# A graph-attention layer on one core: the last stage joins attention's block, and its first block of rows starts inside attention's last step

## The chip, the cores and the metric

One core of one Trainium2 chip runs the whole kernel in one launch. The metric is the device time of one execution in microseconds; a median of several runs is given. TensorE (PE) multiplies matrices and turns tiles, VectorE (DVE) and ScalarE (ACT) work elementwise, GpSimd (POOL) makes masks, SyncE (SP) issues the transfers. Each engine works through its own list of instructions in order; semaphores make one wait for another.

## The reference

One layer of masked attention over 4096 nodes of 256 features, in float32, then a feed-forward net (256 to 1024 and back), each with a layer norm:

```
mask = adj + eye(n)                              # n = 4096
q, k, v = (h @ W.T + b) for each of the three    # 8 heads of 32
scores = where(mask == 0, -1e9, q @ k.T / sqrt(32))
ctx = softmax(scores) @ v                        # by head, then n x 256
h1 = layer_norm(h + ctx @ Wo.T + bo) * g1 + s1
ff = relu(h1 @ W1.T + b1) @ W2.T + b2
h2 = layer_norm(h1 + ff) * g2 + s2
```

## The kernel before

A front part projects keys, queries and values. Attention then runs 128 units; a unit is one head of two tiles of 128 query rows (4 heads of one group, 16 pairs of tiles, 2 groups). Per unit TensorE makes the scores of both tiles in four parts (`score`, L628) into the two-bank PSUM tiles `score_ps`, VectorE adds the mask and finds the maximum (L769), ScalarE takes exponents (L742), TensorE turns them 128 by 128 in fills of four transposes (`turn`, L664) into four PSUM banks `turn_ps`, used in a ring, ScalarE copies three of four fills (L730) and VectorE the fourth (L792), and TensorE weighs the values (`weigh`, L680). VectorE copies the result (`copy_ctx`, L813), TensorE turns it (`turn_sums`, L694), VectorE adds it into the context rows (`add_tiles`, L823) and, behind a pair's fourth head, divides by the sums of exponents (`normalize`, L835); SyncE stores the pair (`store_pair`, L550) to `ctx_dram`. The order on each engine is written out by hand: step v does unit v's turns and weighing and unit v+1's scores, so the last steps have no scores any more, and `turn_sums` of unit v stands in step v+1.

The last stage is a program block of its own behind attention's: no engine enters it before all have ended the first, and SyncE ends with the wait for the last store. It goes over 8 blocks of 512 rows. For each, TensorE turns the context rows (`turn_ctx`, L951), an engine copies them to `ctx_t` (ScalarE, `ctx_copy`, L1023), TensorE projects them (`project`, L961: 16 matmuls), VectorE adds bias and residual and normalizes (`ln1`, L1069 to L1108, with the square root by ScalarE, `root`, L1035), TensorE turns the result (`turn_h1`, L970), ScalarE copies it (`h1_copy`, L1030), TensorE does `up` (L980) and `down` (L991) with ScalarE's relu between (L1052), and VectorE normalizes again (`ln2`). TensorE's order is by hand here too:

```
turn_ctx(0, 0, True); project(0); turn_ctx(1, 1, False); project(1); turn_h1(0, 0)
step b:  turn_ctx(b + 1); up(b); project(b + 1); down(b); turn_h1(b + 1)
         (step 0 without turn_ctx and project; the last without all for b + 1)
```

Weights, rows of biases and gains, and blocks 0 and 1 of context and residual are loaded while attention's last units run (SyncE, L584 to L599), into the memory where the keys were (`k_stack`), which those units no longer read. The last stage's other tiles (`ctx_t`, `h1`, `h1_t`, `hidden`, `pre`, `final` and small ones) take the memory that attention's own tiles had.

Of the kernel before, what the change touches and what calls it, by code (L numbers as in the profile page):

```python
# [5 lines left out]
def build_gnn_layer(nc, x, x_cols_dram, adj, Wq, bq, Wk, bk, Wv, bv, Wo, bo, W1, b1, W2, b2,  # L6
# [56 lines left out]
    with whole:  # L63
# [7 lines left out]
        with ExitStack() as shared:  # L71


            sb, _, _ = allocators(shared)
            wo_cols = sb("wo_cols", [P, KB, D])
            w1_cols = sb("w1_cols", [P, KB, FF])
            w2_cols = sb("w2_cols", [P, FB, D])
            rows_of = {k: sb(f"row_{k}", [P, D]) for k in row_names}
            ctx_in_sb = [sb(f"ctx_in_sb{i}", [P, SUB, D]) for i in range(2)]
            x_in_sb = [sb(f"x_in_sb{i}", [P, SUB, D]) for i in range(2)]  # L80
            b1_cols = sb("b1_cols", [P, FB])
        sb, bank, sem = allocators(whole)
# [53 lines left out]
        with ExitStack() as stage:  # L136
# [378 lines left out]

            block = stage.enter_context(nc.Block())

            @block.sync
            def _(sp):
# [81 lines left out]
                for i in range(2):  # L601
                    sp.wait_ge(ctx_stored[i], 16 * TILES * GROUPS // 2)

# [7 lines left out]
            def _(pe):  # L611
# [88 lines left out]
                for v in range(UNITS + 1):  # L700
# [15 lines left out]
                    weigh(v)  # L716

            @block.scalar
            def _(act):
# [27 lines left out]
                for v in range(UNITS):  # L747
# [10 lines left out]
                    exponent(v + 1, 0, 0)  # L758

            @block.vector  # L760
            def _(dve):
# [78 lines left out]
                for v in range(UNITS + 2):  # L840
# [20 lines left out]
        with ExitStack() as stage:  # L861
            sb, bank, sem = allocators(stage)
            ctx_t = sb("ctx_t", [P, KB, BANK])
            h1 = [sb(f"h1_{i}", [P, SUB, D]) for i in range(2)]
            h1_t = [sb(f"h1_t{i}", [P, KB, BANK]) for i in range(2)]
            hidden = sb("hidden", [P, FB, BANK])
            pre = [sb(f"pre{i}", [P, SUB, D]) for i in range(2)]
            stats = [sb(f"stats{i}", [P, SUB, 6]) for i in range(2)]
            mean_var = [sb(f"mean_var{i}", [P, SUB, 2]) for i in range(2)]
            var_eps = [sb(f"var_eps{i}", [P, SUB]) for i in range(2)]  # L870
            idle = sb("idle", [P, 1])
            std = [sb(f"std{i}", [P, SUB]) for i in range(2)]
            std_inv = [sb(f"std_inv{i}", [P, SUB]) for i in range(2)]
            newton = [sb(f"newton{i}", [P, SUB]) for i in range(2)]
            final = [sb(f"final{i}", [P, SUB, D]) for i in range(2)]
# [5 lines left out]
            ctx_turned = sem("ctx_turned")  # L881
            ctx_copied = sem("ctx_copied_c")
            h1_turned = sem("h1_turned")
            h1_copied = sem("h1_copied")
            wo_done = sem("wo_done")
            wo_read = sem("wo_read")
            h1_ready = sem("h1_ready")
            up_done = sem("up_done")
            up_read = sem("up_read")
            down_done = sem("down_done")  # L890
            down_read = sem("down_read")
            ln_step = sem("ln_step")
            std_ready = sem("std_ready")
            final_ready = sem("final_ready")
            out_stored = [sem(f"out_stored{i}") for i in range(2)]
            PAIRS = BLOCKS // 2

            block = stage.enter_context(nc.Block())

            @block.sync  # L900
            def _(sp):
                def load(b, par):
                    sp.wait_ge(wo_read, 2 * b - 2)
                    sp.dma_start(ctx_in_sb[par][:, :, :], token_block(ctx_dram, b)).then_inc(ctx_in[par], 16)
                    sp.dma_start(x_in_sb[par][:, :, :], token_block(x, b)).then_inc(xr_in[par], 16)

                def store(b, par):
                    sp.wait_ge(final_ready, b + 1)
                    sp.dma_start(token_block(out, b), final[par][:, :, :]).then_inc(out_stored[par], 16)


                for i in range(PAIRS - 1):
                    for par in range(2):
                        load(2 * i + 2 + par, par)
                        store(2 * i + par, par)
                for par in range(2):
                    store(BLOCKS - 2 + par, par)
                for par in range(2):
                    sp.wait_ge(out_stored[par], 16 * PAIRS)

            NORM = 17

            def ln1_before(b):
                return NORM * (2 * b - 1)

            def ln2_before(b, last_block):
                return NORM * (2 * b + (1 if last_block else 2))

            def blockwise(eng, step):

                for b in range(3):
                    step(b, b % 2, b == 0, False)
                for i in range((BLOCKS - 4) // 2):
                    for j in range(2):
                        step(2 * i + 3 + j, (3 + j) % 2, False, False)
                step(BLOCKS - 1, 1, False, True)

            @block.tensor  # L940
            def _(pe):
                pe.wait_ge(wts_in, 48)

                def turn_ctx(b, par, first):

                    pe.wait_ge(ctx_in[par], 8 * (b - par) + 16)
                    for c in range(KB):
                        if not first:
                            pe.wait_ge(wo_read, 2 * b)
                        for s in range(SUB):  # L950
                            last = nc.tensor.transpose(wo_ps[c][:, s * P:(s + 1) * P],  # L951
                                                       ctx_in_sb[par][:, s, c * P:(c + 1) * P], ident[:, :])
                        last.then_inc(ctx_turned, 1)

                def project(b):

                    pe.wait_ge(ctx_copied, 2 * b + 2)
                    for k in range(2):
                        for s in range(2):
                            for c in range(KB):  # L960
                                last = nc.tensor.matmul(wo_ps[k][:, s * D:(s + 1) * D],  # L961
                                                        ctx_t[:, c, (2 * k + s) * P:(2 * k + s + 1) * P],
                                                        wo_cols[:, c, :], start=(c == 0), stop=(c == KB - 1))
                        last.then_inc(wo_done, 1)

                def turn_h1(b, par):
                    pe.wait_ge(h1_ready, b + 1)
                    for c in range(KB):
                        for s in range(SUB):
                            last = nc.tensor.transpose(turn_ps[c][:, s * P:(s + 1) * P],  # L970
                                                       h1[par][:, s, c * P:(c + 1) * P], ident[:, :])
                        last.then_inc(h1_turned, 1)

                def up(b, par, first):
                    pe.wait_ge(h1_copied, 2 * b + 2)
                    for m in range(FB):
                        if not (first and m < 2):
                            pe.wait_ge(up_read, FB * b + m - 1)
                        for c in range(KB):
                            last = nc.tensor.matmul(up_ps[m % 2][:, :], w1_cols[:, c, m * P:(m + 1) * P],  # L980
                                                    h1_t[par][:, c, :], start=(c == 0), stop=(c == KB - 1))
                        last.then_inc(up_done, 1)

                def down(b, first):
                    pe.wait_ge(up_read, FB * b + FB)
                    for k in range(2):
                        if not first:
                            pe.wait_ge(down_read, 2 * b)
                        for s in range(2):
                            for m in range(FB):  # L990
                                last = nc.tensor.matmul(down_ps[k][:, s * D:(s + 1) * D],  # L991
                                                        hidden[:, m, (2 * k + s) * P:(2 * k + s + 1) * P],
                                                        w2_cols[:, m, :], start=(m == 0), stop=(m == FB - 1))
                        last.then_inc(down_done, 1)
# [171 lines left out]
```

## Time and profile before

| | us |
|---|---|
| median of 3 runs | 2292.86 (2291.06 to 2293.85) |
| the profiled execution | 2294.39 |
| its span, first to last instruction | 2292.6 |
| TensorE busy in it | 2249.2 |
| first `up` of the last stage starts | 2025.48 |

The span is the time from the first to the last instruction of the profiled execution; 1.8 us of its time lie around it. All starts are counted from the beginning of the span. Line numbers (L664) are those of the kernel before. In the timeline a row is a run of like instructions of one engine; the number in brackets is the idle time of the engine ahead of it and what ended it. The granted clock is TensorE's, 1.00 at 2.4 GHz and 0.50 at 1.2 GHz.

### The profile page before, as it was taken

The page shows a single profiled execution, that of the slowest core. Times are in us where ns is not written, and L with a number is a line of the kernel's source. Part 1 is how long each engine was busy: PE and PEld are TensorE (multiplying, and loading weights), DVE is VectorE, ACT ScalarE, POOL GpSimd, SP SyncE. Part 2 cuts the span into 40 slices and gives each one's busy share as a digit, 9 for nine tenths or more (in the row PEclk, how much of TensorE's full clock was granted, in tenths as well). Part 3 has the DMA queues.
Part 4 walks back from the last instruction along what each step waited for, and adds up shares of the span by engine and source line. Part 5 has one row for each costly group of instructions (what it writes and reads, how often), then busy time and mean ns, then how long its engine had stood idle before and what let it go on. Part 6 is the DMA issues. An engine that isn't in the chain of part 4 may idle for free. (4 is left out here: it accounts for less than half of the span.)

```text
span 2292.6 us, 50408 instructions
## 1 busy us (share of the span) xinstructions
PE 2249.2 (98%) x19968; PEld 1768.7 (77%) x19968; DVE 1862.3 (81%) x3776; ACT 1924.0 (84%) x2724; POOL 1009.8 (44%) x592
## 2 busy tenths in 40 slices
PE   8999999999999999999899999999999999989997
PEld 4688888888888888888788888888888888757665
DVE  4688888988888889888788888889888888645544
ACT  5499999999999999999899999999999999821221
POOL 6175555555555555553755555555555552000000
PEclk9999999999999999999999999999999999999999
DMA  9642322232222223266332323223222331301110
GB/s 310 217 116 84 87 80 81 80 86 82 83 82 85 82 81 86 85 154 168 107 87 86 86 86 86 80 82 86 82 82 82 86 84 29 96 20 55 56 37 19
DMA packets 152279, 208.80 MB, mean 91 GB/s; under 512 B 16880, under 2 KB 77296, under 8 KB 151280
## 3 DMA queue, kind: packets, MB, share of 16 engines
q1 hardware_dynamic: 151120, 201.39, 30.8%
q0 software_dynamic: 928, 4.19, 0.5%
q8 instruction: 161, 2.64, 0.5%
q14 instruction: 70, 0.57, 0.1%
HBM read 178.26 MB, written 23.07 MB: 88 GB/s over the span
## 5 line engine op out<-in xcount | busy, mean ns | idle before, releaser
L118 POOL TENSOR_SCALAR mask<-adj_part 128x512 bf16<-128x512 int32 x504 | 967.3, 1925 | 890.1 <-DMA adj_part<-in_adj 793.4
L769 DVE CUSTOM_DVE_ANT_0 exps<-score_ps,mask 128x1024 f32<-128x1024 f32 x1024 | 1220.8, 1220 | 49.5 <-PE score_ps L628 27.3
L742 ACT ACTIVATE exps<-exps,neg_max 128x2048 f32<-128x2048 f32 x512 | 1020.6, 1998 | 3.3 <-DVE neg_max L780 3.3
L664 PEld LDWEIGHTS turn_ps<-ident,exps 128*128 128x128 f32 x8192 | 919.1, 140 | 55.1 <-ACT exps L742 2.3
L664 PE MATMUL turn_ps<-ident,exps 128*128 128x128 f32 x8192 | 958.4, 273 | 2.8 <-ACT turned_sb L730 2.5
L730 ACT ACTIVATE turned_sb<-turn_ps 128x512 f32<-128x512 f32 x1536 | 831.0, 597 | 86.5 <-PE turn_ps L664 74.5
L628 PE MATMUL score_ps<-k_stack,q_stack 128*128 128x512 f32 x2048 | 612.3, 420 | 8.1 <-DVE part_max L769 8.1
L680 PE MATMUL turn_ps<-turned_sb,v_sb 128*32 128x256 f32 x8192 | 468.6, 381 | 0.0
L628 PEld LDWEIGHTS score_ps<-k_stack,q_stack 128*128 128x128 f32 x2048 | 336.9, 189 | 124.1 <-issue 54.1
L680 PEld LDWEIGHTS turn_ps<-turned_sb,v_sb 128*32 128x32 f32 x8192 | 253.1, 110 | 175.4 <-issue 21.1
L792 DVE COPY turned_sb<-turn_ps 128x512 f32<-128x512 f32 x512 | 351.2, 686 | 8.4 <-PE turn_ps L664 8.4
L813 DVE COPY ctx_cols<-turn_ps 128x256 f32<-128x256 f32 x128 | 54.3, 424 | 173.2 <-PE turn_ps L680 173.2
L991 PE MATMUL down_ps<-w_cols,hidden 128*128 128x256 f32 x512 | 112.0, 379 | 1.6 <-ACT hidden L1052 1.6
L980 PE MATMUL up_ps<-h_t,w_cols 128*128 128x512 f32 x256 | 112.0, 595 | 1.5 <-ACT h_t L1030 1.5
L991 PEld LDWEIGHTS down_ps<-w_cols,hidden 128*128 128x128 f32 x512 | 97.1, 190 | 16.3 <-ACT hidden L1052 3.2
L1052 ACT ACTIVATE hidden<-up_ps,b_cols 128x512 f32<-128x512 f32 x64 | 44.0, 687 | 67.7 <-PE up_ps L980 67.7
L742 ACT ACTIVATION_READ_ACCUMULATOR exps<-exps,neg_max 128x1 f32 x512 | 97.9, 191 | 0.0
L980 PEld LDWEIGHTS up_ps<-h_t,w_cols 128*128 128x128 f32 x256 | 48.0, 190 | 60.0 <-issue 57.4
L769 DVE DVE_READ_ACCUMULATOR2_ANT part_max<- 128x1 f32 x1024 | 84.7, 83 | 0.0
L1030 ACT ACTIVATE h_t<-c_turn_ps 128x512 f32<-128x512 f32 x16 | 8.7, 595 | 81.4 <-PE c_turn_ps L970 81.4
L369 PE MATMUL turn_ps<-exps,w_cols 128*128 128x512 f32 x128 | 62.5, 642 | 11.1 <-DMA exps<-in_x_T 6.3
L1069 DVE TENSOR_TENSOR pre<-wo_ps,row_bo 128x256 f32<-128x256 f32 x32 | 12.0, 415 | 60.9 <-PE wo_ps L961 60.8
(57 smaller groups left out, 666.2 us busy)
## 6 DMA issues: line engine op xcount, KB each, us to landing
adj_part<-in_adj SPq DMA_DIRECT2D x496, 256.0 KB, 2.8
q_stack<-q_halves SPq DMA_DIRECT2D x256, 64.0 KB, 2.4
q_halves<-turned_sb SPq DMA_DIRECT2D x16, 512.0 KB, 4.5
k_stack<-k_halves SPq DMA_DIRECT2D x16, 512.0 KB, 10.7
exps<-in_x_T SPq DMA_DIRECT2D x8, 512.0 KB, 12.5
k_stack<-exps SPq DMA_DIRECT2D x32, 128.0 KB, 4.3
k_halves<-turned_sb SPq DMA_DIRECT2D x8, 512.0 KB, 5.3
ctx_rows<-ctx_rows_sb SPq DMA_DIRECT2D x64, 64.0 KB, 2.6
```

The source lines that it names most:

```text
L118: nc.gpsimd.tensor_scalar(mask[buf][:, c * CONV:(c + 1) * CONV], adj_part[c % 2][:, :], 0.0, MASKED, ALU.is_equal, ALU.mult).then_inc(adj_ ...
L369: last = nc.tensor.matmul(turn_ps[n % TURN_BANKS][:, :], w_cols[w][:, c, f * P:(f + 1) * P], x_cols[b][:, c, :], start=(c == 0), stop=(c = ...
L628: last = nc.tensor.matmul(score_ps[s][:, c * BANK:(c + 1) * BANK], q_stack[pair_buf + s][:, h, :], k_stack[h][:, k * WIDE + c * BANK:k * W ...
L664: last = nc.tensor.transpose(bank_of(v, FILLS * k + f)[:, j * P:(j + 1) * P], part[:, kt * P:(kt + 1) * P], ident[:, :])
L680: last = nc.tensor.matmul(bank_of(v, WEIGHED_FILL)[j * DK:(j + 1) * DK, 0:PAIRED * P], v_sb[:, head, c * SUB + j, :], turned_sb[c][:, j, : ...
L730: nc.scalar.activation(turned_sb[c][:, :, s, :], bank_of(v, FILLS * k + f)[:, :].rearrange("p (j n) -> p j n", j=SUB), ACT.Copy).then_inc( ...
L742: nc.scalar.activation(exps[s][:, cols], exps[s][:, cols], ACT.Exp, bias=neg_max[:, b, s:s + 1], scale=1.0, accum_out=half_sums[:, b, half ...
L769: nc.vector.tensor_tensor_reduce(out=exps[s][:, part_of(u, k)], in0=score_ps[s][:, :], in1=mask[u // GROUP % 2 * PAIRED + s][:, k * WIDE:( ...
L792: nc.vector.tensor_copy(turned_sb[c][:, :, s, :], bank_of(v, FILLS * k + BY_DVE)[:, :].rearrange("p (j n) -> p j n", j=SUB)).then_inc(dve_ ...
L813: nc.vector.tensor_copy(ctx_cols[:, :], bank_of(v, WEIGHED_FILL)[:, 0:PAIRED * P]).then_inc(ctx_copied, 1)
L980: last = nc.tensor.matmul(up_ps[m % 2][:, :], w1_cols[:, c, m * P:(m + 1) * P], h1_t[par][:, c, :], start=(c == 0), stop=(c == KB - 1))
L991: last = nc.tensor.matmul(down_ps[k][:, s * D:(s + 1) * D], hidden[:, m, (2 * k + s) * P:(2 * k + s + 1) * P], w2_cols[:, m, :], start=(m ...
```

## The change

The last stage has no program block of its own any more. Its functions are made in attention's stage, and attention's block calls them behind, and partly inside, its last step (`LAST` = unit 127).

- Its tiles are now laid out behind the weights and rows that were already in the memory of keys, queries and masks.
- Its eight PSUM banks are attention's: `wo_ps` and `c_turn_ps` are the halves of the two score tiles, `up_ps` and `down_ps` the four ring banks. So the first turn of context waits for the last masking, and the first `up` and `down` for the last two `add_tiles`.
- TensorE does block 0's `turn_ctx` ahead of unit 127's turns and its `project` between that unit's fifth and sixth fill; `turn_ctx(1)` and `turn_h1(0)` stand behind weighing, then the last `turn_sums`, then `project(1)`, then the steps.
- VectorE, not ScalarE, copies the turned context of blocks 0 and 1. It does `ln1(0)` behind its last copy of exponents, ahead of the last two `add_tiles`, the last `copy_ctx` and the last `normalize`.
- ScalarE does the root and `h1_copy` of block 0 behind its last copy. SyncE's list is the same in one piece.

```diff
@@ PSUM of the last stage
-            turn_ps = [bank(f"c_turn_ps{i}") for i in range(2)]
-            wo_ps = [bank(f"wo_ps{i}") for i in range(2)]
-            up_ps = [bank(f"up_ps{i}") for i in range(2)]
-            down_ps = [bank(f"down_ps{i}") for i in range(2)]
+            wo_ps = [score_ps[0][:, i * BANK:(i + 1) * BANK] for i in range(2)]
+            c_turn_ps = [score_ps[1][:, i * BANK:(i + 1) * BANK] for i in range(2)]
+            LAST = UNITS - 1
+            up_ps = [bank_of(LAST, WEIGHED_FILL - 2), bank_of(LAST, SUMS_FILL)]
+            down_ps = [bank_of(LAST, WEIGHED_FILL), bank_of(UNITS, SUMS_FILL)]
@@ new waits
                 def turn_ctx(b, par, first):
                     pe.wait_ge(ctx_in[par], 8 * (b - par) + 16)
+                    if first:
+                        pe.wait_ge(masked, PASSES * UNITS)
...
                         if not (first and m < 2):
                             pe.wait_ge(up_read, FB * b + m - 1)
+                        elif m == 1:
+                            pe.wait_ge(summed, LAST)
...
                         if not first:
                             pe.wait_ge(down_read, 2 * b)
+                        elif k == 1:
+                            pe.wait_ge(summed, UNITS)
@@ TensorE
-                for v in range(UNITS + 1):
+                for v in range(LAST):
...
-                turn_ctx(0, 0, True)
-                project(0)
-                turn_ctx(1, 1, False)
-                project(1)
-                turn_h1(0, 0)
+                turn_ctx, project, turn_h1, back_step = back_tensor(pe)
+                pe.wait_ge(wts_in, 48)
+                turn_ctx(0, 0, True)
+                turn(LAST, 0, 0, 1, 2, 3)
+                turn(LAST, 1, 0)
+                project(0)
+                turn(LAST, 1, 1, 2, 3)
+                turn(LAST, 2, 0, 1, 2, 3)
+                turn(LAST, 3, 0, 1, 2, 3)
+                turn_sums(LAST)
+                weigh(LAST)
+                turn_ctx(1, 1, False)
+                turn_h1(0, 0)
+                turn_sums(UNITS)
+                project(1)
+                blockwise(pe, back_step)
@@ ScalarE
-                ctx_copy(0, True)
-                act.wait_ge(rows_in, 16 * (len(row_names) + 1))
-                ctx_copy(1, False)
-                root(0, 0)
-                h1_copy(0, 0, True)
+                act.wait_ge(rows_in, 16 * (len(row_names) + 1))
+                root(0, 0)
+                h1_copy(0, 0, True)
@@ VectorE
+                def ctx_copy(b):
+                    for c in range(KB):
+                        dve.wait_ge(c_ctx_turned, 2 * b + c + 1)
+                        if b > 0:
+                            dve.wait_ge(wo_done, 2 * b)
+                        nc.vector.tensor_copy(ctx_t[:, c, :], wo_ps[c][:, :]).then_inc(c_ctx_copied, 1)
...
-                for v in range(UNITS + 2):
+                for v in range(LAST):
...
+                add_tiles(LAST - 2)
+                normalize(LAST - 2)
+                add_sums(LAST - 1)
+                copy_ctx(LAST - 1)
+                ctx_copy(0)
+                copy(LAST, 0)
+                invert_sums(LAST - 1)
+                copy(LAST, 1)
+                copy(LAST, 2)
+                copy(LAST, 3)
+                dve.wait_ge(rows_in, 16 * (len(row_names) + 1))
+                ln1(0, 0, True)
+                ctx_copy(1)
+                add_tiles(LAST - 1)
+                normalize(LAST - 1)
+                add_sums(LAST)
+                copy_ctx(LAST)
+                invert_sums(LAST)
+                add_tiles(LAST)
+                normalize(LAST)
+                blockwise(dve, back_step)
                 ln2(BLOCKS - 1, 1, False, True)
```

## Rows read from the trace of the kernel before

**Rows 1.** The page, part 1: busy us (share of the span) and instructions of TensorE.

```profile
PE 2249.2 (98%) x19968; PEld 1768.7 (77%) x19968; DVE 1862.3 (81%) x3776; ACT 1924.0 (84%) x2724; POOL 1009.8 (44%) x592
```

**Rows 2.** The chain of waits, late part: start us, us, what.

```profile
2024.34 1.09 ACT h_t L1030 x2
...
2025.48 14.02 PE up_ps L980 x32
...
2069.95 3.45 PE wo_ps L961 x16
```

**Rows 3.** Timeline, loads and attention's last step: start, us, engine, line, tiles, idle before.

```profile
1969.58 1.82 SPq L599 DMA_DIRECT2D b_cols<-in_L_gnn_b  x1
...
1983.09 1.21 DVE L769 CUSTOM_DVE_ANT_0 exps<-score_ps,mask 128x1024 f32<-128x1024 f32 x1
...
1988.37 0.66 PE L664 MATMUL turn_ps<-ident,exps 128*128 128x128 f32 x4
...
1989.28 1.53 PE L664 MATMUL turn_ps<-ident,exps 128*128 128x128 f32 x12 [0.26 <-ACT exps L742]
...
1991.75 2.45 PE L664 MATMUL turn_ps<-ident,exps 128*128 128x128 f32 x20 [0.94 <-ACT turned_sb L730]
...
1995.01 2.07 ACT L730 ACTIVATE turned_sb<-turn_ps 128x512 f32<-128x512 f32 x4
...
1995.76 3.25 PE L664 MATMUL turn_ps<-ident,exps 128*128 128x128 f32 x28 [1.56 <-ACT turned_sb L730]
...
1998.61 0.69 DVE L792 COPY turned_sb<-turn_ps 128x512 f32<-128x512 f32 x1 [1.06 <-PE turn_ps L664]
...
1999.16 3.66 PE L680 MATMUL turn_ps<-turned_sb,v_sb 128*32 128x256 f32 x64
...
1999.27 0.42 DVE L823 TENSOR_REDUCE ctx_rows_sb<-turn_ps 128x64 f32<-128x256 f32 x1
```

**Rows 4.** Timeline, from attention's last copy to the first projection of the last stage.

```profile
2002.89 0.42 DVE L813 COPY ctx_cols<-turn_ps 128x256 f32<-128x256 f32 x1 [3.13 <-PE turn_ps L680]
...
2003.37 0.44 PE L694 MATMUL turn_ps<-ident,ctx_cols 128*128 128x128 f32 x2 [0.55 <-DVE ctx_cols L813]
...
2004.75 0.81 SPq L550 DMA_DIRECT2D ctx_rows<-ctx_rows_sb  x2
...
2007.44 1.71 PE L951 MATMUL wo_ps<-ident,ctx_in_sb 128*128 128x128 f32 x8 [3.64 <-PEq L136]
...
2009.84 6.02 PE L961 MATMUL wo_ps<-wo_cols,ctx_t 128*128 128x256 f32 x16 [0.69 <-ACT ctx_t L1023]
```

**Rows 5.** Timeline, the first layer norm of the last stage, and beside it.

```profile
2013.75 0.76 DVE L1069 TENSOR_TENSOR pre<-wo_ps,row_bo 128x256 f32<-128x256 f32 x2 [9.03 <-PE wo_ps L961]
...
2016.71 0.69 DVE L1073 TENSOR_TENSOR pre<-pre,x_in_sb 128x512 f32<-128x512 f32 x1
...
2019.37 1.28 ACT L1035 ACT_TABLE_LOAD   x1
...
2019.41 3.72 PE L961 MATMUL wo_ps<-wo_cols,ctx_t 128*128 128x256 f32 x16 [0.79 <-ACT ctx_t L1023]
...
2020.90 0.18 DVE L1092 RECIPROCAL std_inv<-std 128x4 f32<-128x4 f32 x1 [0.52 <-ACT std L1035]
...
2021.91 1.67 DVE L1108 SCALAR_TENSOR_TENSOR h<-pre,std_inv,row_s 128x256 f32<-128x256 f32 x4
```

**Rows 6.** Stretches around the seam: length, busy per engine, granted clock (PEclk), DMA.

```profile
2004.00:2007.00 3.00, 0.00 (x0) 0.00 (x0) 0.69 (x2) 0.00 (x0) 0.00 (x0) 1.00 0.15 44
...
2007.00:2008.00 1.00, 0.56 (x4) 0.59 (x5) 0.00 (x0) 0.00 (x0) 0.00 (x0) 0.85 0.00 0
...
2008.00:2014.00 6.00, 5.31 (x16) 4.10 (x15) 0.25 (x1) 1.20 (x2) 0.00 (x0) 0.50 0.00 0
...
2014.00:2015.00 1.00, 1.00 (x5) 0.86 (x4) 0.97 (x3) 0.00 (x0) 0.00 (x0) 0.74 0.00 0
...
2015.00:2017.00 2.00, 0.86 (x4) 0.40 (x3) 1.93 (x6) 0.00 (x0) 0.00 (x0) 1.00 0.00 0
```

More of the change, by code:

```diff
@@ new lines, in build_gnn_layer, with ln1_before, ln2_before, blockwise @@
+            down_ps = [bank_of(LAST, WEIGHED_FILL), bank_of(UNITS, SUMS_FILL)]
+            NORM = 17
+            def ln1_before(b):
+                return NORM * (2 * b - 1)
+            def ln2_before(b, last_block):
+                return NORM * (2 * b + (1 if last_block else 2))
+            def blockwise(eng, step):
+                for b in range(3):
+                    step(b, b % 2, b == 0, False)
+                for i in range((BLOCKS - 4) // 2):
+                    for j in range(2):
+                        step(2 * i + 3 + j, (3 + j) % 2, False, False)
+                step(BLOCKS - 1, 1, False, True)
@@ new lines, in back_scalar, with h1_copy, root, step @@
+            def back_scalar(act):
+                def ctx_copy(b):
+                    for c in range(KB):
+                        act.wait_ge(c_ctx_turned, 2 * b + c + 1)
+                        act.wait_ge(wo_done, 2 * b)
+                        nc.scalar.activation(ctx_t[:, c, :], wo_ps[c][:, :], ACT.Copy).then_inc(c_ctx_copied, 1)
+                def h1_copy(b, par, early):
+                    for c in range(KB):
+                        act.wait_ge(h1_turned, 2 * b + c + 1)
+                        if not early:
+                            act.wait_ge(up_done, FB * (b - 1))
+                        nc.scalar.activation(h1_t[par][:, c, :], c_turn_ps[c][:, :], ACT.Copy).then_inc(h1_copied, 1)
+                def root(w, before):
+                    act.wait_ge(ln_step, before + 11)
+                    nc.scalar.activation(std[w][:, :], var_eps[w][:, :], ACT.Sqrt).then_inc(std_ready, 1)
+                def step(b, par, first, last):
+                    if not (first or last):
+                        ctx_copy(b + 1)
+                    for m in range(FB):
+                        if m == 2 and not first:
+                            root(1, ln2_before(b - 1, False))
+                        act.wait_ge(up_done, FB * b + m + 1)
+                        if not first:
+                            act.wait_ge(down_done, 2 * b)
+                        nc.scalar.activation(hidden[:, m, :], up_ps[m % 2][:, :], ACT.Relu,
+                                             bias=b1_cols[:, m:m + 1]).then_inc(up_read, 1)
+                    if not last:
+                        root(0, ln1_before(b + 1))
+                        h1_copy(b + 1, 1 - par, first)
+                return root, h1_copy, step
@@ L1138, in _ @@
-                blockwise(dve, step)
+                ctx_copy(1)
[7 more added lines that the diff above has]
+                blockwise(dve, back_step)
                 ln2(BLOCKS - 1, 1, False, True)
```

391 lines of the change are left out of this document (173 added, 218 removed).

## The prediction

> **What bounds the kernel now.** I read the page's busy shares first: TensorE is busy 98% of the span [rows 1], so nothing that shortens another engine inside attention's steady steps matters, and this change doesn't touch those steps. What it can move is the seam between attention and the last stage, so I read the chain of waits next. From 2025.48 us on, where the first `up` of the last stage starts, it is TensorE nearly without a gap, through blocks that repeat [rows 2]: the reader is to see that whatever brings that `up` forward by a microsecond brings the end forward by a microsecond, as the blocks behind it are unchanged. Then the timeline of attention's last step and of the seam [rows 3, 4, 5], and the granted clock over it [rows 6].
>
> In the last step (unit 127) there are no more scores, and TensorE waits for ScalarE: idle 0.94 us before 1991.75 and 1.56 us before 1995.76, its last turn of exponents ends at 1995.76 + 3.25 = 1999.01, weighing at 1999.16 + 3.66 = 2002.82 [rows 3]. VectorE copies the context at 2002.89, the sums are turned at 2003.37, the last pair is normalized and stored from 2004.75, and only then, at 2007.44 after 3.6 us with nothing to do on TensorE, does the last stage's first turn begin [rows 4]. The first projection (16 matmuls) takes 6.02 us there, the second 3.72 us [rows 4, 5]; the granted clock says why: 1.00 up to 2007, 0.50 (1.2 GHz) from about 2007.7 to 2014.5 (means of 0.85 and 0.74 in the two edge slices), 1.00 (2.4 GHz) after [rows 6]. VectorE's first layer norm runs from 2013.75 to 2021.91 + 1.67 = 2023.58 [rows 5]; the turn of its rows and ScalarE's two copies follow, and `up` starts at 2025.48. The way from the last turn of exponents (1999.01) to `up` is thus 26.5 us, of which VectorE's norm is 9.8.
>
> **The change part by part.**
>
> *The turn, copies and projection of block 0 move into the last step.* What they need is there: the last score tile is masked at 1983.09 + 1.21 = 1984.30 and the loads were all issued by 1971.4 [rows 3]. The turn (8 transposes, 0.9 us at 2.4 GHz, half of the 1.71 at the low clock [rows 4]) is placed before the turn of exponents that began at 1988.37 and 1989.28; those ended at 1989.28 + 1.53 = 1990.81 and the next fill waited another 0.94 us, to 1991.75, for ScalarE's first copy [rows 3], so I cost it at nothing; without that cover it costs 0.9. The two copies go to VectorE: 2 x 0.69 us by its copy of the same shape, or 0.52 each by ScalarE's [rows 3]; VectorE has no masks left and waits for fills there, so nothing (1.4 if it didn't). The projection follows the fifth fill of the step: 1991.75 + 4 x 0.12 = 1992.2. At the steady 3.45 us of a projection at 2.4 GHz [rows 2] it ends at 1995.7. Then 11 fills of 4 transposes remain; at 3.25 / 28 = 0.116 us each [rows 3] they are 5.1 us and end at 2000.8, 1.8 us later than before. ScalarE keeps up: three copies of four fills at 2.07 / 4 = 0.52 us [rows 3] are 1.6 us against TensorE's 1.9. The projection thus uses the idle 1.56 us and costs 1.8 to the tail. If the clock were low there it would cost 6.02, and the tail 4.4; the nearest rows, idle spells of 0.94 and 1.56 us with full speed after them, speak for 3.45.
>
> *The layer norm of block 0 starts behind the last copy of exponents.* VectorE's copy at 1998.61 moves to 2000.4 and ends at 2001.1, where the norm starts, beside weighing (to about 2004.6) instead of after it. It was 9.83 us, with 0.52 of waiting for the square root, behind ScalarE's table load of 1.28 [rows 5]. ScalarE is idle now, and VectorE's four multiplications (to 2020.90 - 0.52 = 2020.38 in the old trace) cover load and root even if the load waits for the variance; I take 9.3 and keep 9.8 as the other end. The norm ends at 2010.4. Queued behind it on VectorE are the copies of block 1's turn, unit 126's addition, unit 127's sums and context copy, and the last normalization: all that stood ahead of the norm before. Who waits: TensorE, in its order, first in the turn of block 1's context (free once the norm has read both halves, 2016.71 + 0.69 - 2013.75 = 3.65 us into it, 2004.75, just as weighing ends), then in the turn of h1, until 2010.4.
>
> *Block 1's projection comes onto the path.* Before, it ran beside the norm (2019.41, TensorE idle anyway) [rows 5]. Now it stands behind the turn of h1 and the turn of unit 127's sums, and ahead of `up`. The sums wait for VectorE: from 2010.4 two copies 1.38, the addition 0.42, the sum of two small columns 0.18 (by the reciprocal, as small), and 0.48 from the context copy's start to the turn's (2002.89 to 2003.37) [rows 3 to 5]: 2.46, so 2012.86. The h1 turn (0.9) and its copies (1.09 [rows 2]) fit into these 2.46 us. The sums' turn is 0.44 [rows 4], the projection 3.72 [rows 5]: `up` could start at 2017.0 at full clock.
>
> *The clock.* TensorE has nothing from the end of block 1's turn (about 2005.6) to 2010.4: 4.8 us, more than the 3.6 after which its clock fell. Idle spells of 1.56 and 1.7 us didn't lower it [rows 3, 6]. So I expect the half level for h1's turn, the sums' turn (0.88) and the projection: all at the low level it starts at 2013.74 and takes 6.02, `up` starts at 2019.8. In the trace the level came back 7.1 us after TensorE's restart (2007.44 to 2014.5) [rows 4, 6]; from 2010.4 that is 2017.5: ten matmuls of 6.02 / 16 = 0.376, then six of 0.216, and `up` starts at **2018.8**. This is what I take. The Trainium skill (TensorE: Matmul & The Clock Gate, HAM oscillation — how this bites in real kernels) speaks against a change of this kind: a wait between bursts of matmuls throttles TensorE again and the next burst starts cold. By that rule the start is 2018.8 to 2019.8, without it 2017.0, and the trace of before agrees with the rule at 2007.7.
>
> *The rest.* SyncE's last store moves from 2004.75 to about 2014 and with it block 2's loads, first needed in step 1, behind `up` and `down` of step 0, 14.0 us the first alone [rows 2]: nothing. GpSimd's queue is empty there. The block's seam itself (the wait of every engine for the store) disappears with no other cost. The first `up` and `down` gain waits for unit 126's and 127's additions, done by about 2012.2 and 2014.2, before `up` in every case: nothing. Attention's other 127 steps issue the same instructions.
>
> *Sum:* 2025.48 - 2018.8 = 6.7 us earlier. The profiled execution took 2294.39 us (span 2292.6 and 1.8 around it), so it would take 2287.7; it is 1.5 above the median of the runs, 2292.86, which becomes **2286.2**.
>
> **The rivals.**
> 1. *The clock stays up, or comes back at once.* Then `up` starts at 2017.0, 8.5 us earlier: 2284.4. For it: h1's turn and the sums' turn wake TensorE before the projection. Against it: the longer idle.
> 2. *The last step is stretched more.* The projection at the low level in the middle of the turns (6.02 for 3.45), or ScalarE's copies falling behind, push the norm's start by about 2.6 us more: gain 4.1, 2288.8, no difference that counts. The turns' full speed in the trace speaks against it.
> 3. *The low level lasts into the feed-forward.* Each microsecond of matmuls at half rate loses half of one. The gain of 6.7 is used up when the low level runs 13.4 us beyond 2018.8, to about 2032; slower by over 4.6 it is from 22.6 us beyond on, 2041, which gives 2297.5 or more. The Trainium skill's same page (Part 4: PE-mode transpose) says that transposes don't count as activity of TensorE in the same way, and before the projection TensorE would do nothing else; against it the trace keeps 1.00 through the last step's turns, and its low stretch of 6.8 us began with transposes too. Counted from the projection (2009.84 to 2014.5, 4.7 us) rather than from the restart, the level would come back at 2018.4 and `up` start at 2019.2, within the forecast.
> 4. *The change doesn't do what it says*, a wait early in the last step blocking TensorE. The loads and masks of [rows 3] rule it out.
>
> **How the numbers follow.** Forecast, start of `up` between 2018 and 2020: 0.62. Rival 1: 0.21. Rival 2 or a low level a few microseconds longer: 0.13. Rival 3: 0.04 (rival 4 within these). About 0.2%, 4.6 us, is what a measurement of this kernel can tell from no change; so faster 0.83, same 0.13, slower 0.04. The range runs from rival 1 less a run's scatter of 1.2 (the runs span 2291.06 to 2293.85), 2283.2, to the case of a gain of 4.6 with the same scatter, 2289.5.
>
> **What would show it.** In the new profile: `project` of block 0 between fills near 1992, with 3.5 us; the norm's first addition near 2001; h1's turn near 2010.4; block 1's projection near 2013.5 with 4.5 to 6 us and a granted clock of 0.50 beside it; `up` near 2018.8; and from there on blocks as before. I am wrong if the norm starts after 2003, if the clock is at 1.00 all through, or if the distance from `up` to the end changes.

## The result, and the profile after

| | before | after |
|---|---|---|
| median | 2293.02 us (8 runs) | 2283.65 us (8 runs) |
| after / before | | 0.9961 (95%: 0.9951 to 0.9971), 8.9 us (6.6 to 11.2); the medians differ by 9.4 |
| span of the profiled execution | 2292.6 | 2279.4 |
| weighing of unit 126 to the first `up` | 40.71 | 32.52 |
| first `up` to the end of the span | 267.1 | 267.0 |

The forecast was 2286.2 (6.7 us faster), range 2283.2 to 2289.5. It named the direction and the path; three of its terms were sized too long. The interval of the total still holds the 6.7, but the way to the first `up` shows more: 8.2 us, and 8.8 in a second execution below.

The spans differ by 13.2 us, and not all of that is the change. I measure from a mark that both kernels share: unit 126's weighing, the last work that is the same in both. It starts at 1984.77 before and at 1979.84 after, so 4.9 us of the 13.2 lie ahead of the work that was moved. Most of that is one wait in mid-attention, near 1100 us: TensorE's scores wait for VectorE's masking, which has itself waited for a mask from GpSimd (8.9 us before, 5.0 in the changed kernel). The waits of TensorE from 900 to 1300 us show its part, first in the kernel before, then in the changed one (who waited for whom, us in total, times, longest):

```profile
PE score_ps L628 <- DVE part_max L769: 6.6, 1, 6.6
```

```profile
PE score_ps L895 <- DVE part_max L1061: 2.7, 1, 2.7
```

In eight more executions below it is between 4.7 and 7.0, so 2.7 was a lucky one. From the mark on, the changed kernel's timeline (columns as in [rows 3]; line numbers are those of the changed kernel):

```profile
1979.84 3.66 PE L947 MATMUL turn_ps<-turned_sb,v_sb 128*32 128x256 f32 x64
...
1986.81 0.66 PE L931 MATMUL turn_ps<-ident,exps 128*128 128x128 f32 x4 [0.54 <-ACT turned_sb L1015]
...
1987.30 3.62 PE L613 MATMUL score_ps<-wo_cols,ctx_t 128*128 128x256 f32 x16
...
1990.76 4.97 PE L931 MATMUL turn_ps<-ident,exps 128*128 128x128 f32 x44
...
1995.33 0.69 DVE L1084 COPY turned_sb<-turn_ps 128x512 f32<-128x512 f32 x1 [1.05 <-PE turn_ps L931]
...
1995.87 3.66 PE L947 MATMUL turn_ps<-turned_sb,v_sb 128*32 128x256 f32 x64
1995.93 0.74 DVE L715 TENSOR_TENSOR pre<-score_ps,row_bo 128x256 f32<-128x256 f32 x2
...
1999.72 1.06 PE L603 MATMUL score_ps<-ident,ctx_in_sb 128*128 128x128 f32 x8 [0.18 <-DVE pre L719]
...
2001.06 1.28 ACT L683 ACT_TABLE_LOAD   x1 [4.70 <-DVE var_eps L729]
...
2003.59 1.67 DVE L754 SCALAR_TENSOR_TENSOR h<-pre,std_inv,row_s 128x256 f32<-128x256 f32 x4
2005.32 1.97 PE L622 MATMUL score_ps<-ident,h 128*128 128x128 f32 x8 [4.54 <-DVE h L754]
...
2007.25 0.69 PE L961 MATMUL turn_ps<-ident,ctx_cols 128*128 128x128 f32 x2
...
2007.73 4.79 PE L613 MATMUL score_ps<-wo_cols,ctx_t 128*128 128x256 f32 x16
...
2012.36 12.18 PE L635 MATMUL turn_ps<-h_t,w_cols 128*128 128x512 f32 x28
```

They answer to [rows 3 to 5]. Block 0's projection (L613) now stands at 1987.30 between the fills, and all turns of exponents behind it run without a gap, 44 in 4.97 us, where there was an idle 1.56 before. The norm (L715 to L754) starts at 1995.93, 0.06 us behind the start of weighing, and ends at 2003.59 + 1.67 = 2005.26. TensorE has nothing to do from 2000.78 to 2005.32. The turn of h1 waits for the norm (4.54 us in brackets), the sums' turn for VectorE, and block 1's projection, 4.63 us up to 2012.36 (the rows of neighbours overlap, so its row says 4.79), is the last thing ahead of `up`. The granted clock in these stretches (length; busy us of PE, PEld, DVE, ACT, POOL; granted clock; DMA share; GB/s), against [rows 6]:

```profile
2000.00:2002.00 2.00, 0.78 (x8) 0.54 (x5) 1.92 (x11) 0.94 (x1) 0.00 (x0) 1.00 0.00 0
2002.00:2004.00 2.00, 0.00 (x0) 0.00 (x0) 1.79 (x9) 0.55 (x2) 0.00 (x0) 0.82 0.00 0
2004.00:2006.00 2.00, 0.68 (x3) 0.68 (x4) 2.00 (x6) 0.00 (x0) 0.00 (x0) 0.50 0.00 0
2006.00:2008.00 2.00, 2.00 (x10) 1.64 (x9) 1.29 (x6) 1.19 (x2) 0.00 (x0) 0.50 0.00 0
2008.00:2010.00 2.00, 2.00 (x6) 1.55 (x6) 0.83 (x2) 0.00 (x0) 0.00 (x0) 0.50 0.14 39
2010.00:2012.00 2.00, 2.00 (x11) 1.77 (x10) 1.03 (x3) 0.00 (x0) 0.00 (x0) 0.98 0.12 35
```

From the means of the edge slices, it fell at about 2003.3, in the middle of the idle spell, and was back at 2010.1: low for 6.8 us, as in the kernel before (2007.7 to 2014.5), but earlier against the work.

### The profile page after: what moved, and what is told of

Its sections match the earlier page's. It is cut to its first block, busy times and chain, and to the rows that moved or that the text cites. A ratio compares the mean times of both kernels' runs of the same rounds, so it can differ in the third digit from the quotient of the medians.

```text
span 2279.4 us, 50397 instructions
## 1 busy us (share of the span) xinstructions
PE 2245.0 (98%) x19968; PEld 1767.9 (78%) x19968; DVE 1864.0 (82%) x3780; ACT 1921.7 (84%) x2720; POOL 1010.5 (44%) x592
## 4 chain that ended last, share of the span: by engine, by line
PE 93%; DMA 2%; issue 2%; DVE 1%; POOL 1%; ACT 1%; SPq 0%; DVEq 0%; POOLq 0%; ACTq 0%
PE turn_ps L931 38%; PE score_ps L895 21%; PE turn_ps L947 19%; PE turn_ps L649 5%; PE turn_ps L635 5%; PE score_ps L613 1%; PE turn_ps L961 1%; DMA k_halves<-turned_sb 1%; POOL mask L131 1%; PE turn_ps L382 1%; PE turn_ps L395 1%; DMA bias_v<-in_L_gnn_bv 0%; ACT k_stack L433 0%; PE score_ps L622 0%; DVE exps L1061 0%
## 5 line engine op out<-in xcount | busy, mean ns | idle before, releaser
L649 PE MATMUL turn_ps<-w_cols,hidden 128*128 128x256 f32 x512 | 112.0, 379 | 1.6 <-ACT hidden L694 1.6
L635 PE MATMUL turn_ps<-h_t,w_cols 128*128 128x512 f32 x256 | 111.9, 595 | 0.7 <-ACT h_t L678 0.7
L649 PEld LDWEIGHTS turn_ps<-w_cols,hidden 128*128 128x128 f32 x512 | 97.1, 190 | 16.3 <-ACT hidden L694 3.2
L694 ACT ACTIVATE hidden<-turn_ps,b_cols 128x512 f32<-128x512 f32 x64 | 44.0, 687 | 72.0 <-PE turn_ps L635 72.0
L635 PEld LDWEIGHTS turn_ps<-h_t,w_cols 128*128 128x128 f32 x256 | 48.1, 190 | 59.1 <-issue 57.4
L678 ACT ACTIVATE h_t<-score_ps 128x512 f32<-128x512 f32 x16 | 8.8, 596 | 82.2 <-PE score_ps L622 82.2
L382 PEld LDWEIGHTS turn_ps<-exps,w_cols 128*128 128x128 f32 x128 | 25.0, 199 | 41.3 <-issue 35.0
```

The source lines that it names most:

```text
L382: last = nc.tensor.matmul(turn_ps[n % TURN_BANKS][:, :], w_cols[w][:, c, f * P:(f + 1) * P], x_cols[b][:, c, :], start=(c == 0), stop=(c = ...
L649: last = nc.tensor.matmul(down_ps[k][:, s * D:(s + 1) * D], hidden[:, m, (2 * k + s) * P:(2 * k + s + 1) * P], w2_cols[:, m, :], start=(m ...
```

## The experiments

All numbers called "the seam" below are the distance from the start of unit 126's weighing to the start of the first `up` in a profiled execution. It is the same measure in every kernel and leaves out what scatters ahead of it. Each stands on one execution; the two of the changed kernel differ by 0.6 us, so a few tenths between two seams say nothing by themselves. The gain in the total, from timed runs beside the kernel before on the same chip, stands beside it; 1 us is 0.04%.

| kernel | seam, us | seam gain | total gain, us (95%) |
|---|---|---|---|
| before | 40.71 | | |
| before, TensorE kept busy | 39.35 | 1.4 | 0.9 (-0.9 to 3.0) |
| tail first | 38.23 | 2.5 | 3.7 (1.6 to 5.7) |
| one block, in turn | 35.44 | 5.3 | 7.1 (4.4 to 9.9) |
| changed | 32.52 | 8.2 | 8.9 (6.6 to 11.2) |
| changed again | 31.95 | 8.8 | 12.2 (9.4 to 14.9) |
| kept busy, 40 matmuls | 33.96 | 6.8 | 9.6 (6.9 to 12.4) |
| kept busy, 20 matmuls | 31.14 | 9.6 | 9.6 (6.7 to 12.4) |
| copies by ScalarE | 27.80 | 12.9 | 16.5 (13.3 to 20.0) |
| the same, table loaded early | 27.19 | 13.5 | 14.0 (11.0 to 16.7) |

(The total gain is 1 less the ratio, times the median of before on that chip, 2293 or 2295.)

### Is it the interleaving, or the seam between the blocks?

The rival to the forecast's reason is that the program block's end alone cost most of it. One block, but everything in the old order:

```diff
-                turn_ctx(0, 0, True)
                 turn(LAST, 0, 0, 1, 2, 3)
-                turn(LAST, 1, 0)
-                project(0)
-                turn(LAST, 1, 1, 2, 3)
+                turn(LAST, 1, 0, 1, 2, 3)
...
                 weigh(LAST)
-                turn_ctx(1, 1, False)
-                turn_h1(0, 0)
                 turn_sums(UNITS)
+                turn_ctx(0, 0, True)
+                project(0)
+                turn_ctx(1, 1, False)
                 project(1)
+                turn_h1(0, 0)
```

(ScalarE copies both blocks' turned context, and VectorE's `ln1(0)` stands behind `normalize(LAST)`.)

> The program block is joined, but nothing is interleaved: attention's last step, its sums and normalization first, then turn and projection of block 0, turn and projection of block 1, turn of h1, with the copies on ScalarE and the norm last on VectorE, as before. Measured from the start of weighing of unit 126 to the first `up` (before: 40.7 us, the changed kernel: 32.5). Theory A, the gain is the interleaving, above all the norm beside weighing: joining takes away only the idle 3.6 us ahead of the first turn, so 37.1, and the time is 3.6 us under that of before. Theory B, the seam between blocks cost twice, by its wait and by the low clock that this brought to the first turn and projection: without the wait the clock stays at 1.00 and the norm starts 6.4 us earlier, so 34.3, and the time is 6.4 us under that of before, three quarters of the whole gain with no interleaving at all.

Measured: seam 35.44, total gain 7.1 us. B is much nearer. The timeline of TensorE, and one row of VectorE (the norm's first addition):

```profile
2002.54 1.04 PE L603 MATMUL score_ps<-ident,ctx_in_sb 128*128 128x128 f32 x8
...
2004.32 3.72 PE L613 MATMUL score_ps<-wo_cols,ctx_t 128*128 128x256 f32 x16 [0.74 <-ACT ctx_t L672]
...
2006.45 0.76 DVE L716 TENSOR_TENSOR pre<-score_ps,row_bo 128x256 f32<-128x256 f32 x2 [2.82 <-PE score_ps L613]
...
2010.24 1.06 PE L603 MATMUL score_ps<-ident,ctx_in_sb 128*128 128x128 f32 x8 [2.21 <-DVE pre L720]
...
2012.10 5.41 PE L613 MATMUL score_ps<-wo_cols,ctx_t 128*128 128x256 f32 x16 [0.79 <-ACT ctx_t L672]
...
2017.34 1.04 PE L622 MATMUL score_ps<-ident,h 128*128 128x128 f32 x8
...
2019.11 14.00 PE L635 MATMUL turn_ps<-h_t,w_cols 128*128 128x512 f32 x32 [0.74 <-ACT h_t L679]
```

The granted clock in two stretches of it, columns as above:

```profile
2012.00:2014.00 2.00, 1.91 (x6) 1.59 (x7) 1.41 (x6) 1.53 (x3) 0.00 (x0) 0.66 1.05 371
2014.00:2016.00 2.00, 2.00 (x6) 1.60 (x5) 1.90 (x7) 0.00 (x0) 0.00 (x0) 0.50 0.38 121
```

The first turn follows the sums' turn at once, at full clock; the projection takes 3.72 where it took 6.02 [rows 4], and the norm starts 22.78 us behind the mark (2006.45 - 1983.67) where it started 28.98 behind it: 6.2 us earlier, where B says 6.4. Then the low clock comes after all, later (the last two rows): block 1's projection takes 5.41 us, and since it now ends after the norm, the turn of h1 comes 1.0 us late. These 0.2 and 1.0 are the difference of B's 34.3 to 35.4. So of the seam gain of 8.2 to 8.8 us, 5.3 need no interleaving at all: the wait at the block's end is gone. Of the 3.64 us that TensorE was idle there [rows 4], 0.9 passed before the last store was issued (2003.81 to 2004.75), about 2.1 until SyncE's branch behind its wait for that store (2006.8), and 0.6 from there to the first turn. No kernel here takes away the store's wait alone.

### Was the low clock behind that wait its cost?

```diff
                     turn_sums(v)
                     weigh(v)
+                pe.wait_ge(wts_in, 48)
+                pe.wait_ge(masked, PASSES * UNITS)
+                for i in range(8):
+                    nc.tensor.matmul(score_ps[i % 2][:, 0:D], wo_cols[:, 0, 0:P], wo_cols[:, 1, :],
+                                     start=True, stop=True)
```

> The kernel before with 16 matmuls (8 in the program, 3.5 us, nobody reads them) at the end of attention's block, while the last store lands and TensorE was idle for 3.6 us. Theory A, the low clock behind that wait cost the seam: the first turn takes 1.0 instead of 1.71 and the projection 3.6 instead of 6.02, the norm starts 2.8 us earlier, `up` 37.9 us behind unit 126's weighing instead of 40.7. Of joining's 5.3 us this is half. Theory B, the low clock is harmless, the wait for the store alone costs: 40.7.

Measured: seam 39.35, total 0.9996 of before (0.9987 to 1.0004). The first turn and projection did run at full speed:

```profile
2006.82 1.07 PE L956 MATMUL wo_ps<-ident,ctx_in_sb 128*128 128x128 f32 x8 [0.45 <-PEq L136]
...
2008.62 3.72 PE L966 MATMUL wo_ps<-wo_cols,ctx_t 128*128 128x256 f32 x16 [0.74 <-ACT ctx_t L1028]
...
2010.75 0.76 DVE L1074 TENSOR_TENSOR pre<-wo_ps,row_bo 128x256 f32<-128x256 f32 x2 [6.92 <-PE wo_ps L966]
...
2016.39 5.22 PE L966 MATMUL wo_ps<-wo_cols,ctx_t 128*128 128x256 f32 x16 [0.79 <-ACT ctx_t L1028]
```

The norm starts 26.87 us behind the mark (2010.75 - 1983.88) instead of 28.98, so 2.1 are won there. But the clock falls later (0.52 from 2016 to 2018, 0.63 from 2018 to 2020), and block 1's projection takes 5.22 where it had taken 3.72 [rows 5] and again holds up the turn of h1, by 0.9 us. Half of A's gain is left. In this kernel, keeping TensorE busy over one gap moved the low stretch to a later place; the 1.4 us that remain are a small part of joining's 5.3.

### What is the norm beside weighing worth?

VectorE's order turned round, attention's tail first; block 0's turn and projection stay inside the last step:

```diff
-                turn_ctx(1, 1, False)
-                turn_h1(0, 0)
                 turn_sums(UNITS)
+                turn_ctx(1, 1, False)
+                turn_h1(0, 0)
                 project(1)
...
-                dve.wait_ge(rows_in, 16 * (len(row_names) + 1))
-                ln1(0, 0, True)
-                ctx_copy(1)
                 add_tiles(LAST - 1)
...
                 normalize(LAST)
+                dve.wait_ge(rows_in, 16 * (len(row_names) + 1))
+                ln1(0, 0, True)
+                ctx_copy(1)
```

> The changed kernel with VectorE's order turned round: attention's tail (last additions, context copy, normalization) first, the norm of block 0 behind it; turn and projection of block 0 stay inside the last step, and TensorE turns the last sums right behind weighing. From unit 126's weighing to `up` (before 40.7, changed 32.0 to 32.5, one block in turn 35.4). Theory A, the norm beside weighing is worth what it starts earlier: it now starts about 5.5 us later, the block 1 copies then follow it at once (0.5 us less behind it), so 37 to 37.5, later even than with nothing interleaved, since there the low clock was missing before the norm. Theory B, the order of VectorE matters little, because the context copy that was queued behind the norm now comes early: 33 to 34.

Measured: seam 38.23, total gain 3.7 us. A holds, by 0.7 us more than it said: the norm starts 21.52 us behind the mark (16.09 in the changed kernel), and with two idle spells of 4.62 and 3.66 us TensorE is at the low clock from about 2005.5 until 2019.2, within block 1's projection (granted 0.88 from 2004 to 2006, 0.50 from 2006 to 2018, 0.71 from 2018 to 2020):

```profile
2003.76 0.75 DVE L715 TENSOR_TENSOR pre<-score_ps,row_bo 128x256 f32<-128x256 f32 x2
...
2007.55 1.94 PE L603 MATMUL score_ps<-ident,ctx_in_sb 128*128 128x128 f32 x8 [4.62 <-DVE pre L719]
...
2013.15 1.97 PE L622 MATMUL score_ps<-ident,h 128*128 128x128 f32 x8 [3.66 <-DVE h L754]
...
2014.91 5.72 PE L613 MATMUL score_ps<-wo_cols,ctx_t 128*128 128x256 f32 x16
...
2020.47 13.90 PE L635 MATMUL turn_ps<-h_t,w_cols 128*128 128x512 f32 x32
```

VectorE's order is thus worth 5.7 to 6.3 us of seam. By the seam this kernel is also 2.8 us slower than the one with nothing interleaved, but that is not the price of moving block 0's work: its norm starts 1.3 us earlier than there (21.52 against 22.78). What it loses comes behind the norm's start, 16.7 us to `up` against 12.7. Here, as in the changed kernel (15.9 and 16.4), VectorE copies block 1 behind the norm and block 1's projection follows the turn of h1; in the other, ScalarE copies and the projection runs mostly beside the norm. Block 0's move alone, with block 1 as in the other kernel, was not run.

### What did the change give back?

Two terms were on the path behind the norm: the low clock, and block 1's projection. First the clock, with matmuls that nobody reads in the idle spell:

```diff
                 turn_ctx(1, 1, False)
+                for i in range(20):
+                    nc.tensor.matmul(c_turn_ps[i % 2][:, 0:D], wo_cols[:, 0, 0:P], wo_cols[:, 1, :],
+                                     start=True, stop=True)
                 turn_h1(0, 0)
```

> The changed kernel with 20 matmuls of 256 columns, which nobody reads, between the turn of block 1's context and the turn of h1, where TensorE was idle for 4.5 us. Theory A, the low clock made the h1 turn (1.97 us), the sums' turn and the projection of block 1 (4.63) longer: at 1.00 throughout, the projection takes 3.5 to 3.7, `up` starts 31.2 us behind the start of unit 126's weighing instead of 32.5. Theory B, VectorE's copies and context copy bound this stretch and the clock costs nothing: 32.5. In the total 1.3 us is less than what 5 rounds tell apart; the trace decides.

Its trace shows 40 matmuls in 8.80 us, two for each in the program, so the filling was twice as long as the gap, and the turn of h1 came 4 us late. Block 1's projection took 3.45 us in it (2012.61 to 2016.06). With half as many (`range(10)`):

> As kept_warm, with half the unread matmuls: 40 of them showed in its trace and took 8.8 us, two for each in the program, so they held the turn of h1 back by 4 us. Now 20 show, 4.4 us, and fit into the idle 4.5 us. Theory A, the low clock lengthens the sums' turn and block 1's projection: at 1.00 the projection takes 3.45 (as in kept_warm; changed: 4.6 and 4.05) and `up` starts 31.1 us behind unit 126's weighing instead of 32.0 to 32.5. Theory B, it's bound by VectorE: 32 or more.

```profile
2005.14 4.48 PE L999 MATMUL score_ps<-wo_cols 128*128 128x256 f32 x20
...
2009.84 1.09 PE L622 MATMUL score_ps<-ident,h 128*128 128x128 f32 x8 [0.22 <-DVE h L754]
...
2012.05 3.62 PE L613 MATMUL score_ps<-wo_cols,ctx_t 128*128 128x256 f32 x16
...
2015.50 13.90 PE L635 MATMUL turn_ps<-h_t,w_cols 128*128 128x512 f32 x32
```

Measured: seam 31.14, A to the tenth; the granted clock is 1.00 in every slice from 2000 to 2024. The low clock cost the changed kernel 1.4 us in one execution and 0.8 in the other:

> The changed kernel unaltered, beside the others on one chip. Theory A, its gain is the seam's 8.2 us (40.7 to 32.5) and the rest of any difference between two executions comes from elsewhere: the distance from unit 126's weighing to `up` is 32.5 within 0.3 again, whatever the total is. Theory B, part of the measured 9 us is in attention's steady steps: then the stretch from 100 to 960 us, the same 60 steps in both kernels, is shorter than in the run of before on this chip by 0.5 us or more.

In this second execution of the changed kernel the seam is 31.95. Its block 1 projection took 4.05 us (2010.13 to 2014.18), and the low stretch was 3.4 us long, not 6.8:

```profile
2004.00:2006.00 2.00, 0.00 (x0) 0.00 (x0) 1.79 (x9) 0.94 (x2) 0.00 (x0) 1.00 0.00 0
2006.00:2008.00 2.00, 0.28 (x2) 0.28 (x3) 2.00 (x5) 0.00 (x0) 0.00 (x0) 0.98 0.00 0
2008.00:2010.00 2.00, 1.90 (x10) 1.50 (x9) 1.67 (x6) 1.01 (x2) 0.00 (x0) 0.50 0.00 0
2010.00:2012.00 2.00, 2.00 (x8) 1.72 (x7) 0.85 (x2) 0.19 (x1) 0.00 (x0) 0.67 0.03 8
```

A's 0.3 for the scatter was too narrow, it is 0.6, and this is the clock. Its B did not come: in the stretch from 100 to 960 us that it names, TensorE is busy for 858.48 of the 860 us in this execution and in that of before (from an earlier session; none was profiled beside this one). From the first unit's turns (107.45 and 104.78 us) to the mark, less the one wait above (6.6 and 6.3), is 1870.7 us before and 1871.2 here. Attention's steady steps are no shorter.

Then the projection. ScalarE, idle there, copies block 1's turned context, and TensorE projects ahead of the turn of h1:

```diff
                 turn_ctx(1, 1, False)
+                project(1)
                 turn_h1(0, 0)
                 turn_sums(UNITS)
-                project(1)
...
-                root, h1_copy, back_step = back_scalar(act)
+                root, h1_copy, back_step, ctx_copy = back_scalar(act)
                 act.wait_ge(rows_in, 16 * (len(row_names) + 1))
+                ctx_copy(1)
                 root(0, 0)
...
                 ln1(0, 0, True)
-                ctx_copy(1)
                 add_tiles(LAST - 1)
```

> The changed kernel, but ScalarE copies the turned context of block 1 (VectorE did, behind the norm), and TensorE projects block 1 ahead of the turn of h1. Theory A, the projection of block 1 (4.6 us) and the sums' turn on the path ahead of `up` are what the change gave back: now the projection runs beside the norm, TensorE has work until the norm ends, and `up` starts when h1 is copied, about 2 us behind the norm: 27.8 us from unit 126's weighing instead of 32.5, the time 4.7 us under that of the changed kernel. Theory B, the copies on ScalarE delay the square root and with it the norm by as much as they save: 32 to 33, no difference. A smaller delay of 0.5 us for the root is in A's number.

```profile
2008.72 1.28 ACT L683 ACT_TABLE_LOAD   x1
2008.76 3.72 PE L613 MATMUL score_ps<-wo_cols,ctx_t 128*128 128x256 f32 x16 [0.79 <-ACT ctx_t L671]
...
2010.25 0.18 DVE L738 RECIPROCAL std_inv<-std 128x4 f32<-128x4 f32 x1 [0.51 <-ACT std L683]
...
2012.99 1.09 PE L622 MATMUL score_ps<-ident,h 128*128 128x128 f32 x8 [0.51 <-DVE h L754]
...
2014.82 14.00 PE L635 MATMUL turn_ps<-h_t,w_cols 128*128 128x512 f32 x32 [0.52 <-ACT h_t L678]
```

Measured: seam 27.80, A's number; 2278.27 us against 2282.96 for the changed kernel beside it. Ahead of `up` TensorE is now idle for less than 1 us at a time, and the clock stays at 1.00. The copies' engine and the projection's place were changed together, so what each is worth alone is not shown. What it costs is also there: the table load stands behind the copies, and VectorE waits 0.51 us for the root. One root that nobody reads, right behind the last copy of exponents, takes that away:

```diff
                 root, h1_copy, back_step, ctx_copy = back_scalar(act)
+                nc.scalar.activation(early[:, :], ident[:, 0:1], ACT.Sqrt)
                 act.wait_ge(rows_in, 16 * (len(row_names) + 1))
                 ctx_copy(1)
```

> As act_copies, and ScalarE takes one root of a number nobody reads right behind its last copy of exponents, so that the table is loaded (1.28 us) while it waits. Theory A, the norm no longer waits 0.5 us for the root: `up` 27.3 us behind unit 126's weighing instead of 27.8, the time 0.5 us under act_copies, which a total can't tell apart; the trace shows VectorE's wait gone. Theory B, the load still comes behind the wait for the variance, once more before the real root: 27.8 or later.

```profile
1996.67 1.28 ACT L1047 ACT_TABLE_LOAD   x1
...
2001.70 0.21 ACT L684 ACTIVATE std<-var_eps 128x4 f32<-128x4 f32 x1
...
2007.33 14.00 PE L636 MATMUL turn_ps<-h_t,w_cols 128*128 128x512 f32 x32 [0.52 <-ACT h_t L679]
```

Measured: seam 27.19, with the wait gone, as A says. The totals of the two, 16.5 and 14.0 us under before from different chip sessions, don't order them; by the seam both beat the changed kernel, by 4.2 to 5.3 us.

**What stays open.** In the first of the two sessions of experiments (one block in turn, changed again, 40 matmuls, copies by ScalarE) the total gains exceed the seam gains by 1.8 to 3.6 us, for three of the four kernels by a little more than the interval allows; in the second session they agree within it. The kernel before had a median of 2295.2 us in that first session, against 2293.0 and 2293.2 in the other two, while the changed kernel had 2283.0 and 2283.7, so at least part of the excess is in the time of the kernel before in that session. The stretch ahead of attention's first turns scatters between 103.8 and 109.7 us over the profiled executions, and the wait in mid-attention between 2.7 and 7.0, so executions differ by several us there; whether the joined kernels are also quicker there on average is not shown.

## Why the prediction was right, and where it missed

- **The end follows the first `up`.** It did: 267.1 and 267.0 us from `up` to the end.
- **Block 0's turn and copies at nothing.** ScalarE's first copy of unit 127 starts 6.34 us behind the mark, 6.35 before: nothing.
- **The projection in the step lengthens the tail by 1.8.** The last turn of exponents ends 15.89 us behind the mark (1990.76 + 4.97 - 1979.84), 14.24 before: 1.65. The clock was at 1.00, and rival 2 didn't come.
- **The norm starts at 2001.1, takes 9.3 and ends at 2010.4**, that is 16.33 and 25.63 behind the mark. Measured: 16.09, 9.33, 25.42. The open point, whether the table is loaded ahead of the wait for the variance, is answered: the load comes behind it (2001.06, idle 4.70 before it, ended by the variance), and VectorE's multiplications cover load and root just so.
- **VectorE's work behind the norm, 2.46 us up to the sums' turn: the first term that was mis-sized.** It measured 1.99 (2005.26 to 2007.25). I added the durations of rows; VectorE's instructions overlap their neighbours by some 0.1 us each (the two copies take 1.28 together, and begin 0.08 before the norm ends), and the small sum is covered nearly whole (0.07 from its start to the next).
- **The sums' turn at the low level, 0.88: the second.** It cost 0.48 from its start to the projection's (2007.25 to 2007.73), though the granted clock was 0.50 there: its row is 0.69 us long, and the projection starts before it ends. I doubled the length of a row where the distance between starts counts.
- **The low clock until 7.1 us behind TensorE's restart: the third.** That the long idle would bring TensorE to 1.2 GHz was right, and in the profiled execution the low stretch had the length of that in [rows 6], 6.8 us. But I counted its end from the restart. It began 2 us ahead of the restart, so it ended 4.8 us behind it, and the projection took 4.63 instead of 5.06. In the second execution it began 0.2 us behind the restart but lasted only 3.4, ended 3.6 behind it, and the projection took 4.05. So the end of a low stretch could not be counted from the restart by one trace.
- **The sum.** With the tail's and norm's 0.2, and 0.5, 0.4 and 0.4 of these three terms, `up` came 32.52 us behind the mark instead of 34.0. All four missed the same way.
- **Rival 1**, full clock throughout, gave 2284.4, nearer to the measured total than the forecast; but its condition did not hold, as the granted clock fell to 0.50 in both executions. What it would be worth, the kernel with 20 unread matmuls shows: 31.14, 9.6 us gained by the seam, 1.1 more than the 8.5 that I gave it, for the same VectorE term (0.5), a shorter projection (3.45 for 3.72) and sums' turn (0.28 for 0.44), and the tail's and norm's 0.2.
- **The reason for the gain** was only half told. Of the way of 26.5 us the forecast priced the norm, and said of the block's end only that it disappears "with no other cost"; it never said what joining alone would give. It is 5.3 us of the 8.2 to 8.8.
- **The rules weighed.** The Trainium skill (TensorE: Matmul & The Clock Gate, HAM oscillation — how this bites in real kernels) says that a wait between bursts of matmuls lets TensorE throttle again, so that the next burst starts cold. The trace agrees with it (0.50 behind an idle 4.54 us), and the price was 0.8 to 1.4 us. The Trainium skill's same page (Part 4: PE-mode transpose) says that transposes don't count as activity in the same way. The traces of this case don't bear that out for a clock that is already up: from 1990.76 to 1995.73 TensorE did nothing but transposes, and the granted clock stayed at 1.00 until 2003.3; in all seven executions that do these 44 in a row they take the same 4.97 us. Whether transposes alone would bring the clock up, no run here shows.

## What to carry to other kernels

Ask what a program block's end costs by itself before reordering across it: here the wait of every engine for a last store that TensorE's next work did not need, and for each other, was 5.3 us of the seam, more than the 2.9 to 3.5 that this interleaving added to it. When a long VectorE chain bounds a seam, start it first and put other engines' next work beside it, not behind: leaving block 1's copies on VectorE put a projection of 4.6 us on the path which an idle ScalarE could have taken off. And with block 0's matmuls moved ahead but its norm left behind attention's tail, TensorE was idle in two spells, at the low clock in between, and the seam was 5.7 to 6.3 us longer than with the norm first.

## What the runs showed that I had not expected

With one gap gone, the low clock came later: with TensorE busy across the block's end, or with the block's end gone, block 1's projection (3.72 us before) took 5.22 and 5.41 us. The idle spell ahead of it, before block 1's turn, was only 2.2 us there; in the kernel before, where it was 1.7, the clock stayed at 1.00. Why it fell there is open. The same kernel had a low stretch of 6.8 us in one execution and of 3.4 in another, at the same place, which alone moves the first `up` by 0.6 us. And a float32 matmul of the program shows as two in the trace, 0.22 us each at 256 columns, so fillings have to be counted from the trace.
